# Summing two of sixteen scan states by channel on GpSimd, with C spread over the partitions, in a Mamba + MoE block

## The diff under test

For states 10 and 13 of each group (`BY_ROW`) the scanned states stay by channel: no transposes to tokens and no VectorE sums. C's two columns of a group are stored to DRAM and loaded back as a row spread over 128 partitions (`crow`). GpSimd multiplies h (128 x 1024) by the row, adds the two products, and adds their sum to yz in the next group's slots. KINDS goes from 11 "p" and 5 "s" to 8 "p" and 8 "s". dt is clipped by halves, the dt matmuls begin after u0 is emptied and no longer after u1, weights and tiles are loaded one slot earlier, and all slot tables are in a new order (the tables of TensorE and GpSimd are shown).

```diff
-KINDS = "pppsspspppppppss"
+KINDS = "pspsssspsppsppsp"
 
 BY_ACT = 1
+
+BY_ROW = (10, 13)
+ROWS = len(BY_ROW)
...
 PE_SLOTS = (
-    "U h N i0 G i1 X", "h U yb0 i0 N i1 yb1 G", "X h U i0 xnT i1 N G", "h u0 N U i0 v0 i1 X X U",
-    "N h G i0 op i1 X", "U G h u1 v1 i0 G N h i1", "U X xn2T i0 G i1 dt0 f0 X",
-    "N h dt1 f1 N U i0 i1 logit X G", "h N U i0 i1 G bc N X", "h i0 U i1", "h G G N X U z0 i0 i1 z1",
-    "h X N U G i0 i1 X U rank", "N h i0 i1", "h G X wT0 U N wT1 G i0 i1 h X N X", "i0 U N i1 G h G",
+    "U h N G i0 i1", "h U yb0 i0 i1 X N yb1 G", "X U h i0 xnT G N i1", "h u0 v0 N i0 U U i1 X X",
+    "N G G h op i0 i1 X", "U h u1 v1 G i0 i1 N h", "U X xn2T G i0 i1 dt0 f0 X",
+    "N h dt1 f1 N U i0 i1 G logit", "h X N U G i0 i1 N bc X", "U h i0 i1", "G G X h U N z0 i0 N i1",
+    "h z1 X G U i0 i1 X U rank", "h i0 N i1", "G h X wT0 N G i0 h i1 X X wT1 U N", "i0 U N G i1 h G",
     "i0 U i1 X")
...
 POOL_SLOTS = (
-    "", "d d c c S d c c C C ln1", "", "d C c d gate0 gate1 c C S S", "d C S S", "C c ln2 c C d d d C S", "",
-    "c c c c S d clip S C S d C d C S", "", "", "c c w0 w1 C S d S", "C", "", "c d S C c d S", "",
-    "d C C S S")
+    "", "c d c S d c c d", "", "C C C ln1 d c d ad0 ad1 gate0 gate1 C c c S S", "C S S",
+    "ln2 C d c C C S d d d", "", "c c c c S S d C S C clip0 clip1 w0 d S d", "", "", "c w1 c k0 C C S S", "",
+    "", "C c d S C d c k1 d S", "q1", "C S C d S")
 SP_SLOTS = (
-    "", "W W W Y T", "T Y O W", "Y xl Y W T", "O O T O T Y", "W W T Y Y", "", "W Y T T T O O O", "",
-    "O W W T Y Y W W", "", "Y O T O W O T O W Y", "", "Y Y W", "W T T O O O", "Y Y O T T")
+    "W W W", "", "O Y Y xl", "Y Y O T W T O", "W W T T", "Y Y Y O W T b0 b1 W T Y", "", "O O O O", "T",
+    "W Y T W T W W Y", "", "O T W O Y O Y O T W Y R T", "", "", "Y W W O O Y T O O", "Y T T T")
...
-WEIGHT_LEAD = 2
+WEIGHT_LEAD = 3
 XT_LEAD = 2
-LOAD_LEAD = 5
+LOAD_LEAD = 6
...
+            def store_rows(g):
+                sp.wait_ge(misc_emptied, misc_at["bc", g])
+                for i, n in enumerate(BY_ROW):
+                    if g >= 2:
+                        sp.wait_ge(crow_loaded[i], 16 * (g - 1))
+                    sp.dma_start(c_rows[g % 2, i].rearrange("(c p) -> p c", p=P), bcT[:, g % 2, :, NS + n],
+                                 allow_slow_non_contiguous=True
+                                 ).then_inc(rows_stored, 16)
+
+            def load_row(g, i):
+                sp.wait_ge(rows_stored, 16 * ROWS * (g + 1))
+                at_least(sp, row_scaled, ROWS * (g - 1) + i + 1 if g else 0)
+                sp.dma_start(crow[:, i], c_rows[g % 2, i:i + 1].broadcast_to([P, TOK])).then_inc(crow_loaded[i], 16)
...
-            def clip_dt(g):
-                pool.wait_ge(misc_emptied, max(misc_at["dt0", g], misc_at["dt1", g]))
-                pool.tensor_scalar(dt_sb[:, g % 2], dt_sb[:, g % 2], 1.0, DT_MIN, ALU.min, ALU.max
+            def clip_dt(g, half):
+                pool.wait_ge(misc_emptied, misc_at[f"dt{half}", g])
+                pool.tensor_scalar(dt_sb[:, g % 2, half], dt_sb[:, g % 2, half], 1.0, DT_MIN, ALU.min, ALU.max
                                    ).then_inc(dt_ready, 1)
 
             def weigh_u(g, half):
 
+                pool.wait_ge(dt_ready, HALVES * g + half + 1)
                 if half == 0:
-                    pool.wait_ge(dt_ready, g + 1)
...
+            def scale_by_row(g, i):
+
+                if g is None:
+                    return
+                j = NS * g + BY_ROW[i]
+                pool.wait_ge(crow_loaded[i], 16 * (g + 1))
+                pool.wait_ge(scan_done, HALVES * j + HALVES)
+                if i == 0:
+                    at_least(pool, yz_added, HALVES * g)
+                else:
+                    at_least(pool, misc_in_psum, misc_at["op", g - 1] if g else 0)
+                    at_least(pool, row_added, (ROWS - 1) * g + i - 1)
+                pool.tensor_tensor((y_row if i == 0 else yz)[:], h[:, j % 2], crow[:, i].rearrange(
+                    "p (o t) -> p o t", o=1).broadcast_to([P, HALVES, TOK]), ALU.mult).then_inc(row_scaled, 1)
+
+            def add_row(g, i):
+                if g is None:
+                    return
+                pool.wait_ge(row_scaled, ROWS * g + i + 1)
+                pool.tensor_tensor(y_row[:], y_row[:], yz[:], ALU.add).then_inc(row_added, 1)
+
+            def add_rows(g, half):
+                pool.wait_ge(misc_emptied, misc_at[f"yb{half}", g])
+                if ROWS > 1:
+                    pool.wait_ge(row_added, (ROWS - 1) * (g + 1))
+                else:
+                    pool.wait_ge(row_scaled, g + 1)
+                pool.tensor_tensor(yz[:, half], yz[:, half], y_row[:, half], ALU.add).then_inc(yz_added, 1)
+
             def gate(g, half):
-                pool.wait_ge(misc_emptied, misc_at[f"yb{half}", g])
+                pool.wait_ge(yz_added, HALVES * g + half + 1)
...
             def states_by_token(j):
-                if not 0 <= j < UNITS:
-                    return
-
+                if not 0 <= j < UNITS or j % NS in BY_ROW:
+                    return
+
+                before = last_turned(j)
                 pe.wait_ge(scan_done, 2 * j + 2)
                 for pair in range(PAIRS):
-                    if j and (j - 1) % NS < BY_ACT:
-                        pe.wait_ge(mul_done, sums_before(j - 1, pair, True))
-                    elif j:
-                        pe.wait_ge(mac_done, sums_before(j - 1, pair, False))
+                    if before >= 0 and before % NS < BY_ACT:
+                        pe.wait_ge(mul_done, sums_before(before, pair, True))
+                    elif before >= 0:
+                        pe.wait_ge(mac_done, sums_before(before, pair, False))
...
-                    at_least(dve, hT_in_psum, PAIRS * (j - 1))
+                    at_least(dve, hT_in_psum, PAIRS * turned_before(j - 1) if j else 0)
+                    if j >= 2 and (j - 2) % NS in BY_ROW:
+                        full, n = divmod(j - 2, NS)
+                        dve.wait_ge(row_scaled, ROWS * full + BY_ROW.index(n) + 1)
                     dve.wait_ge(clamp_done, j + 1)
                 dve.wait_ge(db_by_pe, 2 * j + half + 1)
...
-                if n < BY_ACT:
-                    return
-                dve.wait_ge(hT_in_psum, PAIRS * j + pair + 1)
+                if n < BY_ACT or n in BY_ROW:
+                    return
+                dve.wait_ge(hT_in_psum, PAIRS * turned_before(j) + pair + 1)
...
             def skip_input(g, half):
                 dve.wait_ge(misc_in_psum, misc_at[f"yb{half}", g])
                 at_least(dve, misc_in_psum, misc_at["op", g - 1] if g else 0)
+                if half == 0 and ROWS > 1:
+                    dve.wait_ge(row_added, (ROWS - 1) * (g + 1))
```

More of the change, by code:

```diff
@@ L104 @@
 POOL_FIRST = (
-  "clip w0 w1", "c d S", "c d S", "c d S", "c d S", "c d S", "c d S", "c d S", "c d S", "c d S", "c d S",
-  "c d S", "c d S", "c d S", "c d S", "c d S", "c d S")
+    "clip0 w0 clip1 w1", "c d S", "c d S", "c d S", "c d S", "c d S", "c d S", "c d S", "c d S", "c d S",
+    "c d S", "c d S", "c d S", "c d S", "c d S", "c d S", "c d S")
 SP_FIRST = (
[3 rows of a table removed]
+    "xl R", "T W Y O", "T W Y O", "T W Y O", "T W Y O", "T W Y O", "T W Y O", "T W Y O", "T W Y O", "T W Y O",
+    "T W Y O", "T W Y O", "T W Y O", "T W Y O", "T W Y O", "T W Y O", "T W Y O")
 PE_LAST = (
@@ L122 @@
 POOL_LAST = (
-    "", "gate0 S C C", "gate1", "S C ln2 C S S", "S C", "", "", "S S C C S S", "", "", "S C", "S C C C", "",
-    "S S C C C S", "", "S S C C")
+    "", "ad0 ad1 gate0 S C C", "gate1", "S C ln2 C S S", "S C", "", "", "S S C C S S", "", "", "S C",
+    "S C C C", "", "S S C C C S", "", "S S C C")
 SP_LAST = (
@@ L344, in sums_before, with turned_before, last_turned @@
         return PAIRS * (full * BY_ACT + min(n, BY_ACT)) + (pair + 1 if n < BY_ACT else 0)
-    return PAIRS * (full * (NS - BY_ACT) + max(0, n - BY_ACT)) + (pair + 1 if n >= BY_ACT else 0)
+    mine = [m for m in range(BY_ACT, NS) if m not in BY_ROW]
+    return PAIRS * (full * len(mine) + sum(m < n for m in mine)) + (pair + 1 if n in mine else 0)
+def turned_before(j):
+    full, n = divmod(j, NS)
+    return full * (NS - ROWS) + sum(m not in BY_ROW for m in range(n))
+def last_turned(j):
+    return max((m for m in range(max(0, j - NS), j) if m % NS not in BY_ROW), default=-1)
 def of_kind(kind, j):
@@ L354, in build @@
 def build(nc, x, w_in, w_z, w_conv, w_dt, w_bc, w_out, chan, w_router, b_router,
-          w_shared, w_moe, xs0, xs1, ys0, ys1, out):
+          w_shared, w_moe, c_rows, xs0, xs1, ys0, ys1, out):
     xs, ys = (xs0, xs1), (ys0, ys1)
@@ L417, in build @@
         yz = sb("yz", [P, HALVES, TOK])
+        crow = sb("crow", [P, ROWS, TOK])
+        y_row = sb("y_row", [P, HALVES, TOK])
         x1 = sb("x1", [P, X1_RING, CHUNKS, DM])
@@ L531, in build @@
         hT_in_psum = sem("hT_in_psum")
+        rows_stored = sem("rows_stored")
```

(34 more changed lines are left out.)

## The computation

```python
u = causal_conv4(in_proj(layernorm(x)))           # 256 channels; z from the same projection
dt = clip(sigmoid(u @ dt_w.T + dt_b), 1e-4, 1.0)
B, C = u @ B_w.T, u @ C_w.T                       # 16 states
# for each token t, each channel, each of 16 states n:
state = exp(clip(dt * A[n], -5, 5)) * state + dt * B[n] * u + 1e-6
y = sum_n(state[n] * C[n]) + D * u
x = x + (y * silu(z)) @ out_w.T
# then: x = x + shared_expert(layernorm(x)) + sum over the top 2 of 8 experts, weight * expert(layernorm(x))
```

## Where the time went without the edit

| | |
|---|---|
| time, median of 3 runs | 1410.9 us (1407.93 to 1411.27) |
| the profiled execution | 1404.01 us, span 1402.3 us |
| PE busy | 1219.7 us (87%) |
| VectorE (DVE) busy | 1176.0 us (84%) |
| ScalarE (ACT) busy | 902.4 us (64%) |
| GpSimd (POOL) busy | 844.0 us (60%) |
| chain that ended last | PE 40%, DVE 28%, issue 13%, ACT 12%, POOL 5%, DMA 2% |
| granted TensorE clock | 0.971 of full speed, mean |

### One profiled run, no edit

One profiled execution on the slowest core, in us unless ns is written; L12 is line 12 of the kernel. 1 busy time (PEld: TensorE's weight loads), 2 busy tenths in 40 slices (PEclk: granted clock), 3 DMA queues, 4 the chain that ended last, 5 costly groups with the idle time before them and its releaser, 6 DMA issues.

```text
span 1402.3 us, 27101 instructions
## 1 busy us (share of the span) xinstructions
PE 1219.7 (87%) x8709; PEld 1025.0 (73%) x8709; DVE 1176.0 (84%) x2236; ACT 902.4 (64%) x1452; POOL 844.0 (60%) x1354
## 2 busy tenths in 40 slices
PE   6779898899989898998989898998989899887873
PEld 4557676687777777787877777777777777786873
DVE  0799999998898979998898979998898989986423
ACT  4766665577785866776775867777676777663321
POOL 3444544844377764868467764868647783754454
PEclk9999998999999999999999999999999999998997
DMA  6000000032324143133323143143412332355782
GB/s 178 1 1 9 1 9 7 22 117 69 113 82 127 35 143 108 41 124 99 121 69 121 53 144 97 45 130 99 121 59 79 101 111 82 102 175 182 252 260 83
DMA packets 111646, 132.29 MB, mean 94 GB/s; under 512 B 10128, under 2 KB 82704, under 8 KB 111504
## 3 DMA queue, kind: packets, MB, share of 16 engines
q1 hardware_dynamic: 98416, 111.31, 25.8%
q0 software_dynamic: 8192, 16.79, 4.0%
q10 hardware_dynamic: 4896, 2.43, 0.6%
HBM read 102.37 MB, written 28.11 MB: 93 GB/s over the span
## 4 chain that ended last, share of the span: by engine, by line
PE 40%; DVE 28%; issue 13%; ACT 12%; POOL 5%; DMA 2%; SPq 1%; DVEq 0%; POOLq 0%; ACTq 0%
DVE h L1278 12%; DVE yT L1296 10%; PE p_hT L1052 7%; PE p_db L1035 7%; PE p_misc L1059 5%; PE p_dn L1215 4%; PE p_gu L1203 4%; PE p_gu L1194 3%; ACT dA L871 2%; ACT L968 2%; ACT hm L968 2%; PE p_misc L1096 2%; POOL ysel L790 2%; PE p_misc L1112 1%; PE p_misc L1138 1%
## 5 line engine op out<-in xcount | busy, mean ns | idle before, releaser
L1278 DVE TENSOR_TENSOR_SCAN h<-dA,p_db 128x512 f32<-128x512 f32 x512 | 604.0, 1205 | 67.0 <-PE p_db L1035 65.4
L734 POOL TENSOR_SCALAR dBT<-wT,bcT 128x256 f32<-128x256 f32 x704 | 337.8, 480 | 346.5 <-ACT wT L902 138.4
L1296 DVE SCALAR_TENSOR_TENSOR yT<-p_hT,bcT,yT 128x256 f32<-128x256 f32 x960 | 403.1, 472 | 39.4 <-PE p_hT L1052 39.4
L1035 PE MATMUL p_db<-ident,dBT 128*128 128x128 f32 x2048 | 300.6, 278 | 59.3 <-DVE h L1278 54.6
L871 ACT ACTIVATE dA<-dt_sb,A_sb 128x510 f32<-128x510 f32 x512 | 333.0, 711 | 27.5 <-DVE h L1278 26.2
L1035 PEld LDWEIGHTS p_db<-ident,dBT 128*128 128x128 f32 x2048 | 238.0, 143 | 116.4 <-issue 105.2
L1052 PE MATMUL p_hT<-ident,h 128*128 128x128 f32 x2048 | 291.9, 282 | 25.7 <-DVE yT L1296 14.6
L1052 PEld LDWEIGHTS p_hT<-ident,h 128*128 128x128 f32 x2048 | 239.2, 145 | 64.9 <-issue 32.4
L776 POOL DMA_INDIRECT xs_dram<-xn,slot x128 | 127.0, 992 | 69.3 <-DVE expert_of L1402 34.7
L928 ACT ACTIVATE dBT<-wT,eps,bcT 128x256 f32<-128x256 f32 x320 | 163.8, 592 | 0.0
L790 POOL DMA_INDIRECT ysel<-ys_dram,slot x128 | 123.6, 965 | 57.0 <-issue 32.3
(11 more groups left out here) (189 smaller groups left out, 1484.9 us busy)
## 6 DMA issues: line engine op xcount, KB each, us to landing
wring<-w_moe_dram SPq DMA_DIRECT2D x169, 384.0 KB, 4.2
xt<-xs_dram SPq DMA_DIRECT2D x41, 256.0 KB, 3.2
ys_dram<-yo SPq DMA_DIRECT2D x34, 256.0 KB, 2.3
dA<-w_moe_dram SPq DMA_DIRECT2D x16, 384.0 KB, 6.1
x_sb<-x_dram SPq DMA_DIRECT2D x16, 256.0 KB, 4.4
out_dram<-x SPq DMA_DIRECT2D x15, 256.0 KB, 2.4
xs_dram<-ysel SPq DMA_DIRECT2D x4, 512.0 KB, 5.9
xs_dram<-xn,slot POOLq DMA_INDIRECT x128, 2.3
```

Of the source, the lines that this page charges most:

```text
L734: op = pool.tensor_scalar(dBT[:, j % DBT_RING, c], wT[:, g % 2, c], bcT[:, g % 2, c, n:n + 1], STATE_EPS, ALU.mult, ALU.add)
L1035: mm = pe.transpose(p_db[half][:, c * P:(c + 1) * P], dBT[:, j % DBT_RING, c, half * P:(half + 1) * P], ident[:])
L1278: dve.tensor_tensor_scan(h[:, j % 2, half], dA[:, j % DA_RING, half], p_db[half][:], 0.0, ALU.mult, ALU.add).then_inc(scan_done, 1)
L1296: op = dve.scalar_tensor_tensor(yT[:, g % 2, cc], p_hT[pair][:, c], bcT[:, g % 2, cc, NS + n:NS + n + 1], yT[:, g % 2, cc], ALU.mult, ALU.add)
```

## Forecast, written ahead of the run

TensorE and VectorE were taken to bind together; groups going from 80 to about 77.6 us over some 14 full groups give 34 us, less part for ScalarE's and GpSimd's lesser slack: 26 us gained, 1385 us, range 1354 to 1413.

## On the chip

The edit cost 1.2% of the run time.

The kernel after takes 1425.96 us (median of 7 runs, 1422.69 to 1428.99) against 1409.18 us (8 runs, 1406.65 to 1411.29) of the kernel before: a ratio of 1.0119, 95% interval 1.0104 to 1.0135. It is slower by 17 us, where 26 us less had been forecast. The profiled execution has a span of 1423.9 us, and its mean granted TensorE clock is 0.950, where before had 0.971. (The profiled execution of before, 1404.0 us, is 5 us quicker than its median, so the two profiles differ by 21.6 us and not by 17.)

The account below looks back on a forecast made before the run.

Parts of the forecast that it names:

- What TensorE and VectorE save: Transposes fall by 36 us (2.3 a group), VectorE's sums by 54 us (3.4 a group); 34 us of time over full groups.
- the 8 us that the prediction took off those 34: Part of the gain taken off for ScalarE's and GpSimd's lesser slack, leaving a forecast gain of 26 us.
- neither becomes the bound on average: ScalarE and GpSimd, each near 63 us in GpSimd's fullest windows or a group, were forecast not to bound the kernel.
- The size of GpSimd's work: Two products and three additions on GpSimd in each group, forecast at 8.3 to 10.2 us a group.
- the places: In GpSimd's order, a product of about 2 us stands before the scan two states later, the clamps and the state inputs.
- GpSimd's growth: New row work less the state inputs given up: about 3 to 4.5 us more a group on GpSimd.
- ScalarE: Three more states' inputs a group on ScalarE: 98 us more in all, 6.1 us a group, to near 63 us.
- The strongest way to the other side: Four state inputs in a row on ScalarE delay scans 4 us a group against 2.3 saved: about 1435 us; slower, chance 0.18.
- C's rows: Storing C's columns in single elements, a group ahead of their use, was forecast to cost nothing.

## Afterwards

### Why the prediction was wrong

**The main cause.** The change makes the kernel 17 us slower because the work that it gives to GpSimd costs 48 us: with GpSimd's two products, the sum of the two and the additions to yz left out, and every wait kept, the kernel took 1377.9 us in place of 1426.0. Leaving out is no kernel, since two states are then missing, but it prices the work. The account, each step between two measured kernels: 1409 before; 1419 with the new order, leads and shares of ScalarE and GpSimd, but no states by row (+10); 1378 with two states' transposes and sums gone and no work for them on GpSimd (-41); 1408 with GpSimd occupied for as long by fills in place of the products and their sum, and with its real additions to yz (+30); 1426 with the products and their sum (+18). A step is uncertain by some 4 us: by the ratios to the kernel before on the same chip the four are +9, -43, +35 and +16.

**What TensorE and VectorE save** was forecast as 36 and 54 us of work (2.3 and 3.4 us a group), and as 34 us of time if TensorE stayed as full. This was about right: 40 and 55 us of work less, and 41 us of time, between the kernels of 1419 and 1378 us.

**The step that failed** is the 8 us that the prediction took off those 34 for the lesser slack of ScalarE and GpSimd, after it had found that neither becomes the bound on average. The runs showed 48 us for GpSimd's work and 10 us for the new order and shares in its place. The averages themselves held: in an 80 us window GpSimd was busy for 64.3 us and ScalarE for 62.6, with about 63 forecast for both. The size of GpSimd's work was right too (8.3 to 10.2 us a group forecast, 9.6 measured). The prediction did name the places, a product ahead of the scan two states later, ahead of the clamps and ahead of the state inputs, but it set no price on any of them, and an average shows none. (It gave GpSimd's growth as 3 to 4.5 us a group, where its own terms give 2.5 to 4.4; 3.9 was measured, 62.6 us in all.) The scan two states later waited for a product once, for 0.4 us.

Where it cost most, as far as the traces show it, was the state inputs. At every second border between groups GpSimd has the product and the sum, the combination of the experts' results and the first gathers one behind another, with hardly a pause, and the next group's first state input from GpSimd comes behind them. TensorE stood idle for it for 3.0 to 3.6 us each time (3.64 us in group 10), and for 2.6 to 3.8 us with fills in place of the products. With no row work at all TensorE's longest wait for a state input there was 0.5 us, and it was for a scan. The fills and the real additions to yz together cost 30 us, a part of it at the end of the kernel: from the last scan to the end it is 124.6 us with them and 119.2 us without any row work. Moving the 2.36 us sum out of this stretch, into the next group, left the time at 1425.9 us: TensorE's idle time moved one slot on.

**What the prediction did not have** at all is that a running GpSimd instruction holds up VectorE. While a 2.36 us product ran, a routing operation of 0.2 us with two inputs in SBUF (the product `key` of two 128x64 tiles) lasted until the product's end plus 0.08 us. Over the kernel three routing operations (two forms of `key`, and the comparison `passed_ends`) went from 6.6 to 29.1 us, 3.2 us for each of the seven full routings, and the scan and TensorE's next transposes stand behind them. With fills of the same length, which read nothing, these operations took 7.4 us, all of VectorE was busy for 1127.4 us in place of 1153.1, and the kernel took 18 us less; TensorE's wait for the scan behind them fell from 3.40 to 2.11 us (group 10). With the same products and their sum in four pieces each the operations took 13.2 us, and the kernel 1418.9 us. This is the rule of the Trainium skill, page "SBUF — State Buffer", section "Who interferes with whom": a VectorE instruction with two SBUF inputs contends with a GpSimd instruction that reads SBUF, not with one that only writes it. The Trainium skill, page "SBUF — State Buffer", section "SBUF: two separate sides", adds that the one of the two that starts first has the shared ports for its whole instruction, and the other blocks. The trace agrees: beside products `key` lasted until their end (1.52 us), and beside a fill that ran on for 0.27 us it took 0.21 us.

The kernel before had shown it in small: another of its `key` operations (`key<-key,rank`, also of two SBUF tiles) took 0.39 to 0.41 us beside a 0.48 us state input, where it took 0.19 to 0.23 us alone, and once 1.17 us beside a 1.28 us product. As most GpSimd instructions beside the routing were short, the holding was hard to see.

**ScalarE** was forecast to grow by 98 us without being felt, except in the way named as the strongest to the other side. It grew by 100 us in its state inputs, and in the old order the new shares alone made the kernel 41 us slower (1450.8 us). The new order takes 32 us of that back, so ScalarE's load and the order together cost 10 us. How the 10 us divide between the two was not tried, nor the longer leads of the loads and the clip by halves apart from them.

**The clock.** The time at the half granted clock (1.2 GHz) went from 84 to 144 us; 41 of these 60 us lie in the stretch of full groups, at the gaps in slots 1 and 14 of the groups with routing. With idle transposes in these gaps the time at half clock was 97 us and the kernel took 1423.4 us, 2.6 us less. So the clock explains little of the loss.

**The strongest way to the other side** had named ScalarE with 1435 us. The measured 1426 us lie near it, but came there for the most part by way of GpSimd, so that the nearness is luck.

**C's rows** through DRAM cost nothing that shows: in six of the seven groups with a full routing the second product starts 0.14 us after the end of its scan, for which GpSimd had stood idle 6.6 us, and none of the products' named waits is a DMA.

### What to carry to other kernels

Price work that moves to a less busy engine at the place in the order where it stands and by what stands behind it there, not by the engine's mean: 9.6 us a group in 80, on an engine busy for 60% of the time, cost 3 us a group. Before a long instruction that reads SBUF goes to GpSimd, look at which VectorE operations with two SBUF inputs run beside it, and count each as lasting until its end. Short pieces bound the wait but add time of their own: four pieces for one took 0.57 us more of GpSimd each and gained 7 us in all. To price a part of a change, leave out its work but keep its waits, and then put work of the same length that reads nothing in its place. Together with the kernel in which the part is switched off, the runs tell savings, occupation and interference apart.

### What was not expected of the hardware

- An operation on a single partition, `passed_ends` of 1x184, was held for 1.2 us (1.51 us in place of 0.31) by a GpSimd addition on 128 partitions. It ended 0.20 us after the addition.
- A GpSimd product of 128x1024 with C's row, repeated for the two halves, took 2.36 us, as long as the sum of two full tiles, while the product of `ysel` with its weight, repeated along the 128 columns, took 1.90 us at the same 1024 columns. A repeated row saved nothing here; the weight repeated along the innermost columns went with 0.46 us less.
- Raising the mean granted clock from 0.950 to 0.967 by idle work gave 2.6 us of 1426, within the noise. What the lower clock slowed lay, it seems, for the most part in time that was waited for anyway.
